# Another order of the first layer's steps on three engines, and ten more idle products

## The chip, the cores and the metric

The kernel runs on the 8 cores of one Trainium2 chip. Each core computes on its own: no core sends to another. The metric is the time of the slowest core in microseconds (us), measured on the device; the profile is of one execution and shows every core.

## The reference, cut to what matters

Input `x` has 32 batches of 128 tokens with 128 features, and a context of the same shape. Four blocks follow each other, each adding to `x`:

```
x = x + attention0(layernorm(x), context)      # 16 heads of 8, softmax over 128 keys
x = x + ffn0(layernorm(x))                     # 8-bit fake quantisation, scale = max |.| over ALL tokens
x = x + attention1(layernorm(x), context)      # the same with a mask
x = x + moe(layernorm(x))                      # 16 experts, 4 per token, and a shared one
```

The scale of `ffn0` is a maximum over all 32 batches. So every core runs the first attention for all 32 batches, its own four first, and everything after for its own four only.

## The kernel before, in words

The kernel is written with a program per engine and semaphores between them; the order of instructions on each engine is written out by hand. The change touches the first layer alone, `layer(0)`, which is one loop over steps `s` from -12 to 36 on each engine. In step `s` an engine works on several batches at once: batch `s` has its scores and row maxima made, batch `s - 3` (called `t_` in the code, `TL` is 3) its exponentials, batch `s - 4` (`o`) its product with the values, batch `s - 5` its output projection and residual. Batches come in chunks of four; the steps from -9 to -6 and from 0 to 28 also make one "piece" of a later chunk's operands (K, V, the transposed x called XT, Q, in this order, K where `s` is 3 modulo 4).

The parts of a step, with the lines at which the profile shows them:

- `scores(b, half)`, L581, TensorE: two 32-row matmuls into two PSUM banks. From batch 3 on both halves use banks 0 and 1 (`max_bank`), so `scores(b, 1)` waits for `maxima(b, 0)` and `scores(b + 1, 0)` for `maxima(b, 1)`.
- `maxima(b, half)`, L970, VectorE: a reduction of 1024 columns for each half.
- `turn_maxima(b)`, L612, TensorE, then `keep_maxima(b)`, L819, ScalarE, then `store_maxima(b)`, L826: a DMA from ScalarE's queue, which puts the maxima as one row into QDW. `scores_T(b, 0)` waits for its landing.
- `scores_T(b, g)`, L600, TensorE, g from 0 to 3: 512 columns into bank 2 or 3, by turns; each waits for the exponential of two before. `probs(b, g)`, L813, ScalarE: the exponential of one such bank into PT.
- `product_v(b)`, L627, TensorE: 32 matmuls of 25 columns of weights, placed in four column tiles. Its first half waits for `probs(b, 1)`, its second for `probs(b, 3)`. `keep_out_T(b)`, L832, ScalarE; `turn_out(b)`, L639, TensorE; `invert(b)`, L948, and `scale_out(b)`, L955, VectorE; `turn_normed(b)`, L649, TensorE; `keep_out_F(b)`, L837, ScalarE; `project_out(b)`, L653, TensorE; `residual(b)`, L978, VectorE.
- `piece(c, p)`: K is L548, V L553, XT L544, Q L557 on TensorE; `keep_piece` on ScalarE (L789, L797, L778); for K and Q `make_low`, L931, VectorE, for which the next piece waits. `spread_k(c)`, L941: four VectorE copies for each chunk.
- `stats_in`, `stats_out` (L135) and `chunk_max` (L991), VectorE: statistics for the layer norms.
- `warm(n)`, L1163, TensorE: n idle products of ones that nobody reads.

SyncE's queue holds the loads of the context and of x, and stores and loads of the rearranged K and Q; GpSimd normalises, adds biases and splits the experts' weights.

Of the kernel before, what the change touches and what calls it, by code (L numbers as in the profile page):

```python
# [28 lines left out]
P = 128  # L29
# [7 lines left out]
CB = 4  # L37
# [41 lines left out]
def build(nc, x, ctxT, w, consts, outT):  # L79
    ds = bass.ds  # L80
    with ExitStack() as top:
# [49 lines left out]
        bank = [PS[:, n * 512:(n + 1) * 512] for n in range(8)]  # L131
# [79 lines left out]
        K_PIECE, V_PIECE, XT_PIECE, Q_PIECE = range(4)  # L211
# [4 lines left out]
        WARM_AFTER_DOWN, WARM_STEP, WARM_TAIL, WARM_HEAD = 17, 1, 2, 2  # L216
        WARM_MAXIMA, WARM_ROW, WARM_QUANT = 24, 1, 2
        WARM_END = {1: 1, 2: 3, 3: 6, 4: 3}

        def layer(L):  # L220

# [5 lines left out]
            nb = B if first else OB  # L227
            chunks = nb // CB
# [28 lines left out]
            def load_x(eng, n):  # L257
                eng.dma_start(X[:, CB * n:CB * (n + 1), :],
                              x[CB * n:CB * (n + 1)].rearrange("b s d -> s b d")).then_inc(x_in[n], 16)
# [20 lines left out]
            with ExitStack() as own:  # L280
# [44 lines left out]
                def alive(b):  # L325
                    return 0 <= b < nb
# [12 lines left out]
                with nc.Block() as block:  # L339
# [191 lines left out]
                    def _(pe):  # L531
# [150 lines left out]
                        for s in range(START, LAST if first else START):  # L682
                            t_, o = s - TL, s - TL - 1
                            if alive(s):
                                scores(s, 0)
                            if s == 0:
                                pe.wait_ge(otz, 1)
                            if s == 1:
                                turn_biases()
                            elif 0 <= s < TL:  # L690
                                warm(WARM_FILL, bank[4][:, 3 * P:4 * P])
                            if s == LAST - 1:
                                warm(WARM_END[3], bank[5][:, 0:P])
                            if alive(o):
                                product_v(o)
                            if alive(s - 1):
                                turn_maxima(s - 1)
                            if alive(o - 1):
                                turn_normed(o - 1)
                            if alive(t_):  # L700
                                scores_T(t_, 1)
                                scores_T(t_, 2)
                            if alive(s):
                                scores(s, 1)
                            if 0 < s < TL:
                                warm(WARM_FILL, bank[4][:, 3 * P:4 * P])
                            if s == LAST - 2:
                                warm(WARM_END[2], bank[5][:, 0:P])
                            if s == LAST - 1:
                                warm(WARM_END[4], bank[5][:, 0:P])  # L710
                            if alive(o):
                                turn_out(o)
                            for c, p in at_step.get(s, []):
                                if c < 2 or p in (K_PIECE, Q_PIECE):
                                    piece(c, p)
                            if s in (-8, -7):
                                warm(WARM_PIECE)
                            if s == LAST - 3:
                                pe.wait_ge(kept, len(PIECES))
                                pe.wait_ge(low, len(LOWS))  # L720
                                warm(WARM_END[1], bank[5][:, 0:P])
                            if alive(o - 1):
                                project_out(o - 1)
                            if s == LAST - 1:

                                pe.wait_ge(maxed, 2 * nb)
                                pe.wait_ge(kept, len(PIECES))
                                pe.wait_ge(low, len(LOWS))
                                ffn_weights_tensor(pe)
                            if alive(t_):  # L730
                                scores_T(t_, 3)
                            for c, p in at_step.get(s, []):
                                if c >= 2 and p in (V_PIECE, XT_PIECE):
                                    piece(c, p)
                            if alive(t_ + 1):
                                scores_T(t_ + 1, 0)
                        for s in range(START, START if first else LAST):
                            t_, o = s - TL, s - TL - 1
                            if alive(s):
# [31 lines left out]
                    def _(act):  # L771
# [89 lines left out]
                        for s in range(START, LAST if first else START):  # L861
                            t_, o = s - TL, s - TL - 1
                            if s in X_BY_ACT:
                                load_x(act, 2 + X_BY_ACT.index(s))
                            for c, p in at_step.get(s - 1, []):
                                if c >= 2 and p in (V_PIECE, XT_PIECE):
                                    keep_piece(c, p)
                            if alive(o):
                                keep_out_T(o)
                            if alive(s - 1):  # L870
                                keep_maxima(s - 1)
                            if alive(o - 1):
                                keep_out_F(o - 1)
                            if alive(t_):
                                probs(t_, 1)
                            if alive(s - 1):
                                store_maxima(s - 1)
                            if alive(t_):
                                probs(t_, 2)
                            for c, p in at_step.get(s, []):  # L880
                                if c < 2 or p == K_PIECE:
                                    keep_piece(c, p)
                            if s == 1:
                                act.wait_ge(biases_mm, 1)
                                nc.scalar.copy(BO[:, :, :], bank[7][:, 0:2 * D]).then_inc(biases_made, 1)
                                act.wait_ge(clips_in, 16 * len(clip_loads))
                                nc.scalar.activation(SIG[:, :], clips[:, :], ACT.Exp, scale=-1.0).then_inc(expd, 1)
                                spread_second_k()
                            if alive(t_):
                                probs(t_, 3)  # L890
                            if alive(t_ + 1):
                                probs(t_ + 1, 0)
                            for c, p in at_step.get(s, []):
                                if c >= 2 and p == Q_PIECE:
                                    keep_piece(c, p)
                        for s in range(START, START if first else LAST):
                            t_, o = s - TL, s - TL - 1
                            if alive(t_):
# [20 lines left out]
                    def _(dve):  # L919
# [96 lines left out]
                        for s in range(START, LAST if first else START):  # L1016
# [3 lines left out]
                                nc.vector.memset(bank[4][:, 0:2 * S], 0.0).then_inc(otz, 1)  # L1020
                            if alive(s):
                                maxima(s, 0)
                            for c in range(chunks - 1):
                                if s == min(4 * c + CB + TL + 7, LAST - 2):
                                    chunk_max(c)
                            if alive(o - 2) and o - 2 < nb - 2:
                                stats_out(o - 2)
                            for c in range(chunks + 1):
                                if c != 1 and s == (nb if c == chunks else 4 * c - 3 if c else -8):
                                    spread_k(c)  # L1030
                            for c, p in at_step.get(s - 1, []) if s > 0 else []:
                                if (c, p) in low_order:
                                    make_low(c, p)
                            if alive(s):
                                maxima(s, 1)
                            if alive(o):
                                dve.wait_ge(turned, o + 1)
                                invert(o)
                            if alive(o - 1):
                                residual(o - 1)  # L1040
                                if o - 1 >= nb - 2:
                                    stats_out(o - 1)
                            for b in stats_step.get(s, []):
                                stats_in(b)
                            if OB - 1 in stats_step.get(s, []):
                                dve.wait_ge(agg0, OB // 2)
                                normalise_own()
# [112 lines left out]
        def warm(matmuls, at=bank[7][:, 3 * P:4 * P]):  # L1160

            for _ in range(matmuls):
                nc.tensor.matmul(at, onesf[:, :], onesf[:, :], start=True, stop=True)  # L1163
# [760 lines left out]
```

## Time and profile before

| | us |
|---|---|
| Median of 3 runs (lowest, highest) | 292.87 (292.39, 296.58) |
| The profiled execution, its own time | 291.72 |
| Its span on core 0, the slowest (core 5 and core 7, the fastest) | 289.9 (285.1) |
| Mean granted clock of cores 0 to 7 (no time) | 0.982, 0.994, 0.987, 1.000, 1.000, 1.000, 0.994, 1.000 |
| TensorE busy on core 0 (share of the span) | 270.0 (93%) |
| VectorE busy | 222.8 (77%) |
| ScalarE busy | 186.0 (64%) |

A core's span goes from its first to its last instruction; the execution's own time is 1.8 us longer than the longest span. Matmuls are pipelined, so TensorE's busy share counts their latency too; where its speed matters, the time from one start to the next is read. PEclk is the share of full clock granted to TensorE: 1.00 is 2.4 GHz, 0.50 is 1.2 GHz.

### The profile page before, as it was taken

What the parts mean: (1) busy time and instruction counts of PE and PEld (TensorE: products, weight loads), DVE (VectorE), ACT (ScalarE), POOL (GpSimd) and SP (SyncE); (2) the same over time, 40 slices, a digit from 0 to 9 for tenths busy, and PEclk for the clock granted to TensorE, in tenths of its full rate; (3) what the DMA queues carried; (4) which work ended last, traced back from release to release, by engine and by line L of the source; (5) the groups of instructions that cost most, each with busy time, mean ns of one, the idle gap of its engine ahead of it and who ended that gap; (6) DMA issues with size and microseconds to landing.
All of it is one profiled execution on the core that took longest, in us unless ns stands there. A gap on an engine that the chain in (4) does not pass through costs nothing. (4 is left out here: it accounts for less than half of the span.)

```text
span 289.9 us, 6946 instructions; the slowest of 8 cores (285.1 to 289.9 us)
## 1 busy us (share of the span) xinstructions
PE 270.0 (93%) x2451; PEld 159.9 (55%) x2456; DVE 222.8 (77%) x467; ACT 186.0 (64%) x397; POOL 160.2 (55%) x220
## 2 busy tenths in 40 slices
PE   8798999999999999999999987879899898999995
PEld 8564464655555564565645784238773357644442
DVE  3597578989999989899898865999759216778673
ACT  6328567877878777877878547993231573556653
POOL 9179708069789796999192414983055002107771
PEclk9999589999999999999999999999999999999999
DMA  6766544546654655574420000000004000000000
GB/s 136 222 165 166 147 156 102 170 109 188 176 148 121 193 150 170 141 208 122 128 57 5 2 0 2 1 0 3 0 0 107 6 2 0 2 1 1 2 0 36
DMA packets 26004, 24.27 MB, mean 84 GB/s; under 512 B 4145, under 2 KB 23794, under 8 KB 25970
## 3 DMA queue, kind: packets, MB, share of 16 engines
q1 hardware_dynamic: 21072, 18.91, 24.4%
q0 software_dynamic: 1008, 3.34, 3.7%
q10 hardware_dynamic: 3890, 1.57, 2.3%
q8 instruction: 20, 0.33, 0.4%
q14 instruction: 14, 0.11, 0.2%
HBM read 16.33 MB, written 7.34 MB: 82 GB/s over the span
## 5 line engine op out<-in xcount | busy, mean ns | idle before, releaser
L970 DVE TENSOR_REDUCE M<-PS 128x8 bf16<-128x1024 f32 x72 | 87.5, 1221 | 16.5 <-PE PS L581 15.7
L813 ACT ACTIVATE PT<-PS 128x512 f32<-128x512 f32 x144 | 82.9, 594 | 15.9 <-PE PS L600 13.6
L600 PE MATMUL PS<-QDW,KPB 97*128 97x512 f16 x144 | 49.2, 391 | 2.1 <-ACT PT L813 1.2
L1163 PE MATMUL PS<-onesf 128*128 128x128 f32 x312 | 43.1, 286 | 1.4 <-DVE onesf L1151 1.1
L1163 PEld LDWEIGHTS PS<-onesf 128*128 128x128 f32 x312 | 39.3, 199 | 3.5 <-issue 2.3
L627 PE MATMUL PS<-PT,VR 128*25 128x128 f32 x1152 | 39.9, 280 | 0.1
L627 PEld LDWEIGHTS PS<-PT,VR 128*25 128x25 f32 x1152 | 29.3, 105 | 9.7 <-issue 9.0
L581 PE MATMUL PS<-KD,HL 32*128 32x512 f16 x144 | 28.6, 394 | 3.4 <-DVE M L970 1.8
L1619 POOL TENSOR_TENSOR HLE<-HE,HH 128x512 f16<-128x512 f32 x15 | 17.3, 1157 | 19.2 <-ACT HH L1735 19.1
L164 POOL TENSOR_TENSOR RSTD<-VAR,CONST 128x3 f32<-128x3 f32 (+2 forms) x5 | 3.9, 777 | 38.4 <-DVE VAR L159 37.4
L438 POOL TENSOR_SCALAR NWT<-STATS 128x4 f32<-128x4 f32 x14 | 2.8, 197 | 40.1 <-DVE STATS L135 40.1
L581 PEld LDWEIGHTS PS<-KD,HL 32*128 32x128 f16 x144 | 6.8, 91 | 32.5 <-DVE M L970 17.2
L832 ACT COPY OT<-PS 128x256 f32<-128x256 f32 x36 | 13.4, 372 | 16.5 <-PE PS L627 16.5
L600 PEld LDWEIGHTS PS<-QDW,KPB 97*128 97x128 f16 x144 | 15.9, 111 | 8.0 <-ACT PT L813 3.7
L948 DVE RECIPROCAL REC<-PS 128x16 f32<-128x16 f32 x36 | 9.0, 250 | 13.3 <-PE PS L639 13.2
L789 ACT ACTIVATE HL<-PS,packed 128x512 f16<-128x512 f32 x17 | 11.7, 689 | 9.7 <-PE PS L548 7.7
L135 DVE BATCH_NORM_STATS2 STATS<-X 128x6 f32<-128x256 f32 x34 | 14.2, 421 | 4.1 <-DMA X<-in_x 4.0
L1532 ACT ACTIVATE SL<-PS,SWX 128x512 f32<-128x512 f32 (+1 forms) x24 | 16.6, 754 | 0.5 <-remote 0.5
L639 PE MATMUL PS<-packed,OT 128*128 128x128 f32 x72 | 15.7, 300 | 0.2 <-ACT OT L832 0.2
L653 PEld LDWEIGHTS PS<-packed,OF 128*128 128x128 f32 x72 | 11.9, 191 | 6.4 <-issue 5.7
L1793 DVE TENSOR_TENSOR HU<-PS,SLE 128x512 f32<-128x512 f32 x17 | 11.5, 689 | 4.8 <-PE PS L1625 4.7
L439 POOL TENSOR_TENSOR NWT<-NWT,CONST 128x4 f32<-128x4 f32 x14 | 14.3, 1022 | 1.2
(223 smaller groups left out, 569.6 us busy)
## 6 DMA issues: line engine op xcount, KB each, us to landing
k_scratch<-HL SPq DMA_DIRECT2D x27, 128.0 KB, 3.1
q_scratch<-HL SPq DMA_DIRECT2D x27, 128.0 KB, 2.8
KPB<-k_scratch SPq DMA_DIRECT2D x9, 384.0 KB
QDW<-q_scratch SPq DMA_DIRECT2D x36, 96.0 KB
CX<-in_ctxT SPq DMA_DIRECT2D x9, 256.0 KB, 4.5
X<-in_x SPq DMA_DIRECT2D x6, 256.0 KB, 4.8
w_raw<-in_w POOLq DMA_DIRECT2D x6, 256.0 KB, 4.2
w_raw<-in_w POOLq DMA_DIRECT2D x3, 320.0 KB, 3.9
```

Of the source, the lines that this page charges most:

```text
L135: return nc.vector.bn_stats(STATS[:, which, b:b + 2, :].rearrange("p j s -> p (j s)"), X[:, b:b + 2, :].rearrange("p j d -> p d j"))
L439: link(nc.gpsimd.tensor_tensor(r, v, CONST[:, 1, :], ALU.pow))
L581: ins = nc.tensor.matmul(bank[at + k], HL[rows, u, q_hi, tok], KD[rows, u, :, tok], start=first, stop=True, tile_position=(rows.start, 0))
L600: nc.tensor.matmul(bank[2 + g % 2], KP[u][0:MROW + 1, g, tok], QD[u][0:MROW + 1, g, :, tok], start=first, stop=True).then_inc(st_mm, 1)
L627: ins = nc.tensor.matmul(bank[4][32 * c:32 * c + VS, half * S:(half + 1) * S], values[:, start:start + VS], PT[:, b % 2, n // HG, n % HG * ...
L639: ins = nc.tensor.transpose(bank[6][:, half * S:(half + 1) * S], OT[:, b % 2, half * S:(half + 1) * S], identf)
L813: nc.scalar.activation(PT[:, b % 2, g, :], bank[2 + g % 2], ACT.Exp, scale=SCALE).then_inc(exped, 1)
L832: nc.scalar.copy(OT[:, b % 2, :], bank[4][:, 0:2 * S]).then_inc(ot_kept, 1)
L970: nc.vector.tensor_reduce(M[:, b % 2, 2 * HG * half:2 * HG * (half + 1)], PS[:, at:at + 1024].rearrange("p (h t) -> p h t", t=S), AX.X, AL ...
L1163: nc.tensor.matmul(at, onesf[:, :], onesf[:, :], start=True, stop=True)
L1532: nc.scalar.activation(SL[0:rows, m % RING, :], bank[m % 2][0:rows, :], ACT.Silu, scale=SWX[0:rows, i:i + 1]).then_inc(silu, 1)
L1619: return engine.tensor_tensor(HL[:, j % SLOTS, :], hidden(j), HH[:, j % SLOTS, :], ALU.subtract)
```

## The change

Within each step of the first layer's loop the same operations stand in another order on TensorE, ScalarE and VectorE; nothing is computed differently. On TensorE `scores_T(t_, 0)` moves from the end of the step before to right behind `scores(s, 0)`, `scores_T(t_, 2)` behind `scores(s, 1)`, `turn_maxima` behind `turn_normed` and `scores_T(t_, 1)`, and all pieces stand ahead of `project_out`. On ScalarE the fourth exponential `probs(b, 3)` and the keeping of a piece move to the start of the next step, and `store_maxima(b)` moves from step b + 1 to the early part of step b + 2 (from batch 3 on). On VectorE `spread_k` comes a step later, `chunk_max` a step earlier, `stats_in` moves between the two maxima from step 4 on, and `stats_out` behind `invert`, a step later. Ten idle products are added: six at the end of step 2, four behind `scores(3, 1)`.

```
+        WARM_FIRST, WARM_SECOND = 6, 4
 # TensorE, step s
+                            if alive(t_):
+                                scores_T(t_, 0)
                             if alive(o):
                                 product_v(o)
-                            if alive(s - 1):
-                                turn_maxima(s - 1)
                             if alive(o - 1):
                                 turn_normed(o - 1)
                             if alive(t_):
                                 scores_T(t_, 1)
-                                scores_T(t_, 2)
+                            if alive(s - 1):
+                                turn_maxima(s - 1)
                             if alive(s):
                                 scores(s, 1)
+                            if s == TL:
+                                warm(WARM_SECOND, bank[4][:, 3 * P:4 * P])
+                            if alive(t_):
+                                scores_T(t_, 2)
...
                             for c, p in at_step.get(s, []):
-                                if c < 2 or p in (K_PIECE, Q_PIECE):
-                                    piece(c, p)
+                                piece(c, p)
...
+                            if s == TL - 1:
+                                warm(WARM_FIRST, bank[4][:, 3 * P:4 * P])
                             if alive(t_):
                                 scores_T(t_, 3)
-                            for c, p in at_step.get(s, []):
-                                if c >= 2 and p in (V_PIECE, XT_PIECE):
-                                    piece(c, p)
-                            if alive(t_ + 1):
-                                scores_T(t_ + 1, 0)
 # ScalarE, step s
+                            if alive(t_ - 1):
+                                probs(t_ - 1, 3)
                             for c, p in at_step.get(s - 1, []):
-                                if c >= 2 and p in (V_PIECE, XT_PIECE):
+                                if c >= 2:
                                     keep_piece(c, p)
+                            if alive(t_):
+                                probs(t_, 0)
+                            if s > TL + 1 and alive(s - 2):
+                                store_maxima(s - 2)
                             if alive(o):
                                 keep_out_T(o)
                             if alive(s - 1):
                                 keep_maxima(s - 1)
+                                if s <= TL:
+                                    store_maxima(s - 1)
                             if alive(o - 1):
                                 keep_out_F(o - 1)
-                            if alive(t_):
-                                probs(t_, 1)
-                            if alive(s - 1):
-                                store_maxima(s - 1)
-                            if alive(t_):
-                                probs(t_, 2)
...
                             if alive(t_):
-                                probs(t_, 3)
-                            if alive(t_ + 1):
-                                probs(t_ + 1, 0)
+                                probs(t_, 1)
+                                probs(t_, 2)
 # VectorE, step s
-                            for c in range(chunks - 1):
-                                if s == min(4 * c + CB + TL + 7, LAST - 2):
-                                    chunk_max(c)
-                            if alive(o - 2) and o - 2 < nb - 2:
-                                stats_out(o - 2)
                             for c in range(chunks + 1):
-                                if c != 1 and s == (nb if c == chunks else 4 * c - 3 if c else -8):
+                                if c != 1 and s == (nb if c == chunks else 4 * c - 2 if c else -8):
                                     spread_k(c)
...
+                            if s >= CB:
+                                for b in stats_step.get(s, []):
+                                    stats_in(b)
+                            for c in range(chunks - 1):
+                                if s == min(4 * c + CB + TL + 6, LAST - 2):
+                                    chunk_max(c)
+                            if s > nb and alive(o - 2) and o - 2 < nb - 2:
+                                stats_out(o - 2)
                             if alive(s):
                                 maxima(s, 1)
...
+                            if s <= nb and alive(o - 3):
+                                stats_out(o - 3)
                             if alive(o - 1):
                                 residual(o - 1)
```

## Rows read from the trace of the kernel before

**Rows 1.** Cores: span of each and its mean granted clock.
```profile
core 0: 289.9 us, clock 0.982
...
core 4: 286.4 us, clock 1.000
...
core 7: 285.1 us, clock 1.000
```
**Rows 2.** Windows of core 0, busy by engine, PEclk, DMA share.
```profile
30.00:38.00 8.00, 7.95 (x54) 4.36 (x54) 3.56 (x5) 3.73 (x9) 4.59 (x6) 0.50 0.54 141
```
**Rows 3.** Timeline of core 0, TensorE, step 3: start, us, idle before.
```profile
27.25 0.39 PE L600 MATMUL PS<-QDW,KPB 97*128 97x512 f16 x1 [1.02 <-ACT PT L813]
```
**Rows 4.** Timeline of core 0, TensorE, steps 15 (K piece) and 16 (V piece).
```profile
81.15 0.39 PE L581 MATMUL PS<-KD,HL 32*128 32x512 f16 x2
...
83.97 1.10 PE L548 MATMUL PS<-CX,packed 128*128 128x512 f32 x2
...
85.65 0.39 PE L581 MATMUL PS<-KD,HL 32*128 32x512 f16 x2
85.97 1.07 PE L627 MATMUL PS<-PT,VR 128*25 128x128 f32 x32
86.86 0.22 PE L612 MATMUL PS<-packedb,M 128*16 128x128 bf16 x1
87.01 0.33 PE L649 MATMUL PS<-packed,OQ 128*128 128x128 f32 x1
87.18 0.60 PE L600 MATMUL PS<-QDW,KPB 97*128 97x512 f16 x2
87.71 0.39 PE L581 MATMUL PS<-KD,HL 32*128 32x512 f16 x2
88.03 0.44 PE L639 MATMUL PS<-packed,OT 128*128 128x128 f32 x2
...
89.95 0.39 PE L581 MATMUL PS<-KD,HL 32*128 32x512 f16 x2
```
**Rows 5.** Timeline of core 0, TensorE, starts of steps 18 and 19.
```profile
94.24 0.39 PE L581 MATMUL PS<-KD,HL 32*128 32x512 f16 x2 [0.39 <-DVE M L970]
...
98.50 0.39 PE L581 MATMUL PS<-KD,HL 32*128 32x512 f16 x2
```
**Rows 6.** Timeline of core 0, VectorE, step 15 and the two maxima of step 17.
```profile
83.13 0.74 DVE L931 SCALAR_TENSOR_TENSOR HL<-PS,packed,HL 128x512 f16<-128x512 f32 x1
...
90.45 1.22 DVE L970 TENSOR_REDUCE M<-PS 128x8 bf16<-128x1024 f32 x1 [0.52 <-PE PS L581]
...
92.97 1.22 DVE L970 TENSOR_REDUCE M<-PS 128x8 bf16<-128x1024 f32 x1
```
**Rows 7.** Groups by line, VectorE, window 51.2 to 120.9; busy, mean, idle before.
```profile
L970 DVE TENSOR_REDUCE M<-PS 128x8 bf16<-128x1024 f32 x32 | 39.1, 1220 | 4.5 <-PE PS L581 4.0
```
**Rows 8.** Timeline of core 0, TensorE, step 33.
```profile
156.33 0.39 PE L600 MATMUL PS<-QDW,KPB 97*128 97x512 f16 x1 [0.21 <-ACT PT L813]
156.65 1.07 PE L627 MATMUL PS<-PT,VR 128*25 128x128 f32 x32
157.66 0.33 PE L649 MATMUL PS<-packed,OQ 128*128 128x128 f32 x1
```
**Rows 9.** Timeline of core 1, TensorE, second layer.
```profile
223.60 0.38 PE L600 MATMUL PS<-QDW,KPB 97*128 97x512 f16 x1
223.91 0.22 PE L612 MATMUL PS<-packedb,M 128*16 128x128 bf16 x1
```
**Rows 10.** Tile MT: its DMA's issue in step 16, and all landings.
```profile
87.67 0.51 ACTq L826 DMA_DIRECT2D QDW<-MT  x1
...
DMA to landing us min/median/max: 1.6/2.6/5.3
```
**Rows 11.** The costliest groups of the page, ScalarE's exponentials.
```profile
L813 ACT ACTIVATE PT<-PS 128x512 f32<-128x512 f32 x144 | 82.9, 594 | 15.9 <-PE PS L600 13.6
```
**Rows 12.** Timeline of core 0, ScalarE, step 17: the V piece kept.
```profile
90.55 0.64 ACT L797 COPY VR<-PS 128x512 f32<-128x512 f32 x1
```

More of the change, by code:

```diff
@@ L871, in _ @@
                                 keep_maxima(s - 1)
+                                if s <= TL:
+                                    store_maxima(s - 1)
                             if alive(o - 1):
                                 keep_out_F(o - 1)
-                            if alive(t_):
-                                probs(t_, 1)
-                            if alive(s - 1):
-                                store_maxima(s - 1)
-                            if alive(t_):
-                                probs(t_, 2)
                             for c, p in at_step.get(s, []):
-                                if c < 2 or p == K_PIECE:
+                                if c < 2:
                                     keep_piece(c, p)
@@ L889, in _ @@
                             if alive(t_):
-                                probs(t_, 3)
-                            if alive(t_ + 1):
-                                probs(t_ + 1, 0)
-                            for c, p in at_step.get(s, []):
-                                if c >= 2 and p == Q_PIECE:
-                                    keep_piece(c, p)
+                                probs(t_, 1)
+                                probs(t_, 2)
                         for s in range(START, START if first else LAST):
@@ L1042, in _ @@
                                     stats_out(o - 1)
-                            for b in stats_step.get(s, []):
-                                stats_in(b)
+                            if s < CB:
+                                for b in stats_step.get(s, []):
+                                    stats_in(b)
                             if OB - 1 in stats_step.get(s, []):
```

## The prediction

> **What bounds the kernel now.** I read the cores first. Core 0 has 289.9 us at a mean clock of 0.982, core 4 has 286.4 and core 7 has 285.1 at full clock [rows 1]. The cores don't wait for each other, so the slowest one sets the time, and its lost clock is part of it. The windows of core 0 place the loss: from 30 to 38 us, in steps 3 to 5, TensorE runs at 0.50, which is 1.2 GHz, with 7.95 of 8 us busy, so all its work takes twice as long [rows 2]. Ahead of that it stood: in step 3 it waited 1.02 us for the exponential of `scores_T(0, 0)`, with `scores(3, 1)` queued behind the waiting instruction [rows 3].
>
> The second view is TensorE's timeline in the steady steps. Read by starts, it has one matmul group behind the other: step 16 goes from 85.65 to 89.95, that is 4.30 us, with no idle time on any row [rows 4]. Step 15 takes 4.50 (81.15 to 85.65) and step 18 4.26 (94.24 to 98.50) [rows 4, 5]. Step 17 takes 4.29 (89.95 to 94.24) although its piece is the short one; at its end TensorE stands 0.39 us for VectorE's second maxima [rows 4, 5]. Four steps make 17.35 us. VectorE's view says why: in step 17 it has so much between its two maxima that they start 2.52 us apart [rows 6]. Otherwise VectorE waits for `scores`, 4.5 us in 16 steps [rows 7]. So three steps in four are TensorE's, one is VectorE's, and both have little to spare.
>
> **TensorE's new order, term by term.** The same matmuls run, but what follows what sets the start-to-start times.
> - `scores_T(t_, 0)` now stands between `scores` and `product_v`. A 600 ahead of a 627 takes 0.32 (156.33 to 156.65) [rows 8]. As the second of a pair it took 0.21: the pair took 0.53 (87.18 to 87.71), and the one ahead of the 581 0.32 of that [rows 4, 8]. That is +0.11.
> - `product_v` to `turn_maxima` to `turn_normed` took 0.89 + 0.15 = 1.04 [rows 4]. Without 612 between, 627 to 649 takes 1.01 [rows 8]: -0.03.
> - Then came 600, 600, 581 in 0.53 [rows 4]. Now it is 600, 612, 581: 0.31 for the first [rows 9] and, for the second, the 0.15 that 612 takes ahead of 649 [rows 4], so 0.46: -0.07.
> - `scores_T(t_, 2)` now stands between 581 and 639. What follows a 581 comes 0.32 later (85.65 to 85.97, 87.71 to 88.03) [rows 4]; the 600 adds about 0.21 as above: +0.21.
>
> The sum is +0.22 us of TensorE in each step. Those groups alternate between 32-row, 25-column and full matmuls; the new order changes kind seven times in a step, the old five, and each change costs 0.1 more than none (0.32 against 0.21). The rule for this stands in the Trainium skill, TensorEngine Tiling (Array Packing), Key Properties: changing the tiling mode drains TensorE. It speaks against this change; going only by the number of matmuls, which doesn't change, the term would be 0, and by that rule, the trace agrees.
>
> **What the new order gives back.** In step 15 the K piece starts 0.45 after `turn_out` (83.52 is 0.32 behind the 581; 83.97) where 0.27 is the usual distance, as the Q piece's `make_low` ends only at 83.87 (83.13 + 0.74) [rows 4, 6]. It now comes ahead of `stats_in`, so -0.18. In step 17 `spread_k` and `stats_out` leave the place between the maxima, and `stats_in` and `chunk_max`, shorter together, come in; the later `scores(s, 1)` also gives VectorE 0.2 more room there. So the 0.39 goes. Four steps then take 4.53 (K), 4.52 (V), 4.12 (XT) and 4.48 (Q), 17.65 against 17.35: **+0.3 per chunk**. Six chunks between steps 4 and 28 make +1.8. In steps 29 and 30, without a piece, VectorE sets the step, and its second maxima come 0.2 later with `scores(s, 1)`: +0.4. **Together +2.2 us.** Bounds: -3.4 if the distances don't grow (then 0.39 + 0.18 are won in each of six chunks), +4.7 if 612 ahead of 581 costs 0.1 more than the 0.15 taken, in 25 steps.
>
> **ScalarE and its DMA.** `probs(b, 3)` now starts a step with `product_v`'s second half behind it. `scores_T(b, 3)` starts 0.31 ahead of the step, its exponential is over 0.7 us into it (0.594 each [rows 11]), and the second half of `product_v` would start at about 1.0 (0.32 + 0.32 + half of 0.89): hidden by 0.3. If that cover is gone, the excess is paid in each step. Four exponentials and the piece's 0.64 [rows 11, 12] are 3.0 us of ScalarE's step and leave 1.4 for three small copies. The pieces of K and Q are kept, and so stored by SyncE's queue, 1 to 1.5 us later; the loads behind them are asked for three steps later, so nothing.
>
> `store_maxima` was issued 2.02 us into step b + 1 (87.67 against 85.65) [rows 4, 10] and needed at the end of step b + 2: 6 us. Now it is issued about 1.3 us into step b + 2 (exponential 0.59, piece 0.64 [rows 11, 12]) and needed 0.32 us into step b + 3: **about 3.5 us**, 3.1 in an XT step. Landings take 1.6 to 5.3 us, median 2.6 [rows 10]. So the median is covered by 0.9, the longest is not, by 1.8. Behind the waiting `scores_T(t_, 0)` stand `product_v` and `scores(s, 1)`, so each excess is paid in full. I take two late ones of 0.4 us, **+0.8 us**; bounds 0 and 4.
>
> **Clock and idle products.** Ten of them cost about 0.11 each. The six stand where the next is `scores(3, 0)`, which was not waiting, the four where TensorE waits for ScalarE anyway. In return the 1.02 us stand [rows 3] is no longer ahead of `scores(3, 1)`. I take **+0.3** (0 to 1.1). Filling the stand should keep the clock at 2.4 GHz in steps 3 to 5. What this is worth: core 0 without its loss would be like core 4 or core 7, so 3.5 to 4.8 us [rows 1], I take **-4.1**; the lower bound of the gain is 0.
>
> **The sum.** Core 0: 289.9 - 4.1 + 2.2 + 0.8 + 0.3 = 289.1. Core 4, which had no loss: 286.4 + 3.3 = 289.7. The slowest is then near 289.4. The profiled execution's own time was 1.8 over its span (291.72), so **291.2**. The median of the runs shown is 292.87, 0.4% above that execution; I put this down to more lost clock in them, which would go too, and don't add it. I predict **291.0 us**.
>
> **Rivals.**
> - *VectorE's balance counts in full* (chance 0.14). The distances on TensorE turn out as in the old pairs. VectorE's 4.5 us of waiting in 16 steps [rows 7] is the most that can be won there, some 0.28 per step; half of it over 28 steps is 4 us. Core 4: 286.4 - 4 + 0.5 = 282.9, a time of 284.7. Against it: the rows for 600 before 627 and before 612 [rows 8, 9].
> - *The distances cost half as much and no DMA is late* (0.12): 286.4 + 1 = 287.4, a time of 289.2.
> - *The clock falls on some core all the same* (0.18). The landing waits of the first steps leave TensorE standing again. The time is then 291.2 + 4.1 = 295.3. For it: four of eight cores show a mean clock under 1.000 (the table), so little separates the two.
> - *Slower: late landings in each step* (0.07). If the row of maxima lands 3.9 us or more after its issue in most steps, `scores_T(t_, 0)` becomes the bound, at 0.4 us times 28 steps = 11 us: 302. It decides from a slack of 3.5 us. Against it: the median of 2.6. For it: the longest of 5.3, and the issue now comes closer behind the loads of KPB and the stores of Q.
> - *My forecast* (0.49): 289.5 to 293.
>
> **Range and chances.** The range 286.5 to 295.5 leaves out most of the first rival and all of the fourth, about 2 in 10. A difference under 2% is about what a measurement of this kernel can't tell from no change; 2% faster is 287.0, slower 298.7. Faster: 0.15, the first rival and the edge of the second. Slower: 0.07, the fourth. Same: 0.78.
>
> **What would show it.** Right: the granted clock is 1.00 on all cores; no start-to-start distance changes but those named; 600 ahead of 627 at 0.31 to 0.32; V steps of 4.5 us; XT steps of 4.1; no TensorE idle time put down to VectorE's maxima in XT steps; a few waits of L600 for `QDW<-MT`. Wrong: V steps of 4.3 or less, VectorE's idle time under 0.1 per step, waits of L600 for that DMA in most steps, or of `product_v` for ScalarE, or windows from 26 to 40 us at 0.50.

## The result and the profile after

The changed kernel took **302.88 us** (median of 5 runs, 299.72 to 305.11) against 292.87 of the kernel before (5 runs beside it): a ratio of 1.031, 95% interval 1.025 to 1.036. It is slower. The forecast was 291.0 with a range to 295.5.

The profiled execution took 304.03 us. Some executions, this one too, count as slow, as the cores of one die run longer at a lower clock or the time is well above the kernel's fastest; medians here are of all executions, ratios and intervals of the fast ones alone. I read core 5, at full clock on both sides, and core 0 only where the clock itself is the matter. The cores of after (span, mean granted clock):

```profile
core 0: 301.5 us, clock 0.976
core 1: 298.5 us, clock 0.994
core 2: 299.3 us, clock 0.994
core 3: 302.2 us, clock 0.982
core 4: 299.6 us, clock 0.989
core 5: 295.9 us, clock 1.000
core 6: 293.0 us, clock 0.999
core 7: 295.0 us, clock 1.000
```

Core 5 had 285.1 us before, as core 7 [rows 1], so 10.8 us were lost with no clock lost. `scores_T` is now L601, `probs` L815, the maxima's store L828. The costliest groups of the page (core 3; busy, mean ns of one, idle just before and what ended most of it) name the wait at once:

```profile
L970 DVE TENSOR_REDUCE M<-PS 128x8 bf16<-128x1024 f32 x72 | 87.6, 1223 | 25.5 <-PE PS L582 22.8
L815 ACT ACTIVATE PT<-PS 128x512 f32<-128x512 f32 x144 | 81.5, 590 | 31.4 <-PE PS L601 30.2
L601 PE MATMUL PS<-QDW,KPB 97*128 97x512 f16 x144 | 55.9, 393 | 10.2 <-DMA QDW<-MT 10.0
```

On core 3 TensorE stands 10.0 us ahead of `scores_T` for the landing of the row of maxima. ScalarE and VectorE, behind it in the chain, stand longer than before: 31.4 us where the exponentials had 15.9 [rows 11]. Over the cores these waits sum to 7.0, 6.8, 9.1, 10.0, 7.8, 6.1, 2.7 and 5.9 us. In the kernel before, core 0 waited so once, for 0.2 us, and no core for more than 1.3. The timeline of core 5 of after, TensorE, shows where (start, us, idle before in brackets). It is the first `scores_T` of a step each time, ten times on this core, three of them here:

```profile
40.53 0.38 PE L601 MATMUL PS<-QDW,KPB 97*128 97x512 f16 x1 [1.09 <-DMA QDW<-MT]
50.05 0.38 PE L601 MATMUL PS<-QDW,KPB 97*128 97x512 f16 x1 [0.58 <-DMA QDW<-MT]
...
105.31 0.38 PE L601 MATMUL PS<-QDW,KPB 97*128 97x512 f16 x1 [1.32 <-DMA QDW<-MT]
```

By stages, core 5, read by the starts of VectorE's maxima and of the first QX (us):

| | before | after | experiment 1 |
|---|---|---|---|
| to the first maxima | 15.1 | 15.5 | 15.8 |
| steps 0 to 8 | 31.7 | 34.1 | 32.9 |
| step 8 to the second maxima of step 31 | 101.0 | 106.9 | 101.5 |
| to the first QX of the feed-forward block | 21.8 | 24.0 | 24.0 |
| the rest | 115.5 | 115.5 | 115.5 |

The 10.8 us are 0.4 + 2.4 + 5.9 + 2.1. The last of these, behind the steady steps, is none of the terms of the forecast.

### The profile page after: what moved, and what is told of

Same layout as the page of the kernel before. It is cut to its first block and busy times, and to the rows that moved or that the text cites. A ratio compares the mean times of both kernels' runs of the same rounds, so it can differ in the third digit from the quotient of the medians.

```text
span 302.2 us, 6991 instructions; the slowest of 8 cores (293.0 to 302.2 us)
## 1 busy us (share of the span) xinstructions
PE 276.1 (91%) x2476; PEld 163.3 (54%) x2476; DVE 226.0 (75%) x467; ACT 185.8 (61%) x397; POOL 160.2 (53%) x220
## 5 line engine op out<-in xcount | busy, mean ns | idle before, releaser
L815 ACT ACTIVATE PT<-PS 128x512 f32<-128x512 f32 x144 | 81.5, 590 | 31.4 <-PE PS L601 30.2
L601 PE MATMUL PS<-QDW,KPB 97*128 97x512 f16 x144 | 55.9, 393 | 10.2 <-DMA QDW<-MT 10.0
L1169 PE MATMUL PS<-onesf 128*128 128x128 f32 x332 | 45.9, 287 | 1.4 <-DVE onesf L1157 1.1
L1169 PEld LDWEIGHTS PS<-onesf 128*128 128x128 f32 x332 | 41.9, 200 | 4.2 <-issue 3.0
L628 PE MATMUL PS<-PT,VR 128*25 128x128 f32 x1152 | 41.2, 285 | 0.1
L628 PEld LDWEIGHTS PS<-PT,VR 128*25 128x25 f32 x1152 | 30.0, 107 | 9.8 <-issue 8.9
L601 PEld LDWEIGHTS PS<-QDW,KPB 97*128 97x128 f16 x144 | 15.8, 111 | 25.9 <-issue 19.0
L821 ACT ACTIVATE MT<-PS 16x128 f16<-16x128 f32 x36 | 9.5, 265 | 15.1 <-PE PS L613 15.0
L135 DVE BATCH_NORM_STATS2 STATS<-X 128x6 f32<-128x256 f32 x34 | 13.5, 402 | 3.9 <-DMA X<-in_x 3.9
L1741 ACT CAST HH<-HE 128x512 f16<-128x512 f32 x16 | 9.8, 615 | 8.0 <-DVE HE L1808 7.9
```

The source lines that it names most:

```text
L135: return nc.vector.bn_stats(STATS[:, which, b:b + 2, :].rearrange("p j s -> p (j s)"), X[:, b:b + 2, :].rearrange("p j d -> p d j"))
L601: nc.tensor.matmul(bank[2 + g % 2], KP[u][0:MROW + 1, g, tok], QD[u][0:MROW + 1, g, :, tok], start=first, stop=True).then_inc(st_mm, 1)
L628: ins = nc.tensor.matmul(bank[4][32 * c:32 * c + VS, half * S:(half + 1) * S], values[:, start:start + VS], PT[:, b % 2, n // HG, n % HG * ...
L815: nc.scalar.activation(PT[:, b % 2, g, :], bank[2 + g % 2], ACT.Exp, scale=SCALE).then_inc(exped, 1)
```

## The experiments

My theory A: the store of the maxima, issued one place later in the chain, lands too late in many steps; this is most of the loss. Rival B: TensorE's new order and ScalarE's dependencies cost more than read, whatever the store does. Rival C: the ten idle products or VectorE's order make it.

**1. The change with the store at its old place.** Kernel after, with

```
-  if s > TL + 1 and alive(s - 2):
-      store_maxima(s - 2)            # behind probs(t_, 0)
...
+  if alive(s - 1):
+      store_maxima(s - 1)            # between probs(t_, 1) and probs(t_, 2)
```

> The changed kernel, with one thing put back: store_maxima(b) is issued in step b + 1 again, between probs(t_, 1) and probs(t_, 2). Theory A (the time went into TensorE's waits for the landing of the maxima's row, and into clock that is lost behind such waits): TensorE's waits for QDW<-MT fall from 3 to 10 us per core to under 1, no core shows half clock in the steady steps, and the time falls by 7 to 10 us, to 293 to 296, a ratio to the kernel before of 1.00 to 1.01. Theory B (the new order of the matmuls and of ScalarE's work costs the time itself): the waits go, but others take their place, and the time stays above 299.

Measured: 293.94 us, ratio to before 1.003 (0.9996 to 1.007). The waits are gone (one of 0.3 us on each of two cores), all clocks are 0.998 to 1.000, and the spans are 288.5 to 291.0. So the store's place makes 8.9 of the 10.0 us between the medians, and B isn't what made the kernel slower than before (what the new orders do cost is in experiment 7). The store is now asked for 6.1 us (XT step) to 6.5 us ahead of its use. The landings, 1.6/2.8/5.4 us on core 5 (least, median, most), are only somewhat shorter: medians of 2.4 to 2.8 us over the cores, against 2.6 to 3.1 in the changed kernel.

**2. The late store alone.** Kernel before, with

```
+  if s > TL + 1 and alive(s - 2):
+      store_maxima(s - 2)            # at the start of step b + 2
...
-  if alive(s - 1):
+  if s <= TL and alive(s - 1):
       store_maxima(s - 1)
```

> The kernel before, with one thing changed: from batch 3 on store_maxima(b) is issued early in step b + 2, as in the changed kernel, in the old order of all else. scores_T(b, 0) is needed at the end of step b + 2 there, some 3 us later. Theory A: landing waits of 5 to 10 us per core appear in the old order too, some cores lose clock in the steady steps, and the time is 299 to 304. Theory B: under 1 us of waits, 292 to 294.

Measured: 304.35 us (298.82 to 315.66, 5 runs), ratio 1.022 (1.013 to 1.030); the ratio rests on two executions, of 298.82 and 300.60 us. The slack is nearly that of the change, 3.3 to 4.3 us in the steps with a piece. In the profiled execution, of 311.16 us, the waits sum to 3.0 to 13.6 us over the cores and mean clocks fall to 0.950 to 1.000. So the late store alone makes most of the loss, without any of the rest (1.022 of the change's 1.031). One on core 5 and one on core 3, timeline of TensorE:

```profile
100.64 0.38 PE L600 MATMUL PS<-QDW,KPB 97*128 97x512 f16 x1 [2.52 <-DMA QDW<-MT]
...
56.67 0.59 PE L600 MATMUL PS<-QDW,KPB 97*128 97x512 f16 x1 [3.54 <-DMA QDW<-MT]
```

**3. VectorE's order alone.** Kernel before, with `stats_in`, `chunk_max` and `stats_out` moved as in the change and `spread_k` a step later (`4 * c - 3` to `4 * c - 2`).

> The kernel before with VectorE's new order alone. By the steps of the prediction the 0.39 us of waiting in the XT steps and the 0.18 of the K steps go, and nothing is paid on TensorE: steps of 4.3, 4.3, 3.9 and 4.3, 16.8 us for four against 17.35 to 17.58, so 3 to 4 us less. Against it stands a cost seen in the changed kernel's trace: the spread of the last K piece (L941, step 32) takes 3.58 us there, not 1.13, beside GpSimd's splitting of weights, which came later because stats_out is a step later; if that is VectorE's order alone, it shows here too and takes 2 us back. Time 289 to 292. If the balance is worth nothing: 292 to 294.

Measured: 292.4 us, ratio 1.000 (0.996 to 1.004), just above what I expected. The steps tell more than the total: four of them take 16.65 us (4.26, 4.29, 3.84, 4.26) where they took 17.35 or 17.58. From step 4 to the second maxima of step 31 core 5 takes 113.65 us against 117.84, so it wins 4.2. Then it gives back 3.4 us in the stretch behind them; and single landing waits in the first steps, up to 4.4 us in all on core 6, come on top. In the stretch behind, the last `spread_k` takes 3.81 us. Timeline of core 5 of this kernel, VectorE and GpSimd:

```profile
148.97 3.81 DVE L941 TENSOR_SCALAR KD<-HL,packed 128x512 f16<-128x512 f16 x4
...
148.85 1.04 POOL L475 CAST experts_hi<-w_raw 128x1024 f16<-128x1024 f32 x1
149.96 2.14 POOL L477 TENSOR_TENSOR experts_lo<-w_raw,experts_hi 128x1024 f16<-128x1024 f32 x1
```

The four copies took 1.13 us in the kernel before, where GpSimd's split of the experts' weights was over ahead of them. As `stats_out` comes a step later, GpSimd normalises a step later, and the split behind it in its queue slides onto the copies. The clock is part of the 3.4 us: TensorE stands 2.21 us behind the copies, and then runs at half clock for a while, on this core and six others. Windows of core 5 of this kernel:

```profile
153.00:158.00 5.00, 4.33 (x42) 2.69 (x43) 3.79 (x16) 2.44 (x6) 2.54 (x8) 0.66 0.00 0
```

Core 1, the one that keeps its clock there, takes 24.17 us for the stretch where core 5 takes 25.26.

**4. The ten idle products alone.** Kernel before, with `WARM_FIRST, WARM_SECOND = 6, 4` and the two calls of `warm`.

> The kernel before with the ten idle products alone. Each is two matmul records of 0.11 us, so they are 2.2 us of TensorE, not 1.1: six of them (1.3 us) in the path at the end of step 2, the four partly beside a wait. If they keep the clock up, all eight cores show 1.00 from 26 to 40 us and step 3 begins within 0.1 us of the same time on all, 1.1 us later than the fastest cores now; the slowest core loses its 3 to 4 us of half clock, and the time is 289.5 to 292. If they don't, some core shows 0.50 there again, and the time is 293 to 295.

Measured: 291.57 us, ratio 0.995 (0.990 to 0.999). The clock is 0.999 or 1.000 on all cores but core 4 (0.993), which first waited 1.0 us for the row of batch 0, and spans are 286.8 to 288.2 on the others. Steps 0 to 4 take 16.15 us on six of them where core 5 and core 7 took 14.9 before: the fastest cores pay 1.3 us, and the slowest ones win. So rival C falls for the products, as with experiment 3 (ratio 1.000) for VectorE's order.

**5. VectorE's order, with GpSimd's last split a step earlier.** Experiment 3, and

```
-  if s == 8 * n + 4 * half + 10:
+  if s == 8 * n + 4 * half + 10 - (n == 2 and half == 1):
       split_weights(...)
```

> The kernel before with VectorE's new order, and GpSimd's last split_weights one step earlier (29, ahead of normalise_out, which waits for statistics that now come a step later). Theory: GpSimd's CAST and TENSOR_TENSOR of the split (3.2 us) lay over VectorE's last spread of K and drew it from 1.13 to 3.8 us. With the split earlier the spread takes 1.13 again, the stretch from the last maxima of step 31 to the first QX falls from 24.2 to 26.5 us back to about 21.9, and the 4 us won in the steps stay: 288 to 290, ratio 0.985 to 0.99. If the stretch is long for another reason (stats_out or the later chunk's maximum), it stays above 24 and the time near 292.

Measured: **287.17 us** (285.93 to 289.19), ratio 0.982 (0.977 to 0.987), faster than both kernels by more than the interval; whether it is by 2% isn't settled. Of the 3.4 us at the tail 3.2 are back (22.03 against 25.26), and the copies take what they took before:

```profile
146.72 1.13 DVE L941 TENSOR_SCALAR KD<-HL,packed 128x512 f16<-128x512 f16 x4
```

Steady steps are unchanged from experiment 3 (33.3 us for eight). Cores 4 and 6 still lost clock (0.986, 0.994).

**6. Experiment 5 with the ten idle products.**

> The same as the run with VectorE's order and the earlier split, and the ten idle products. They took 0.5% off the kernel before by keeping the clock up in steps 3 to 8, while adding 0.5 to 1.9 us to a core that loses no clock. Here they should do the same: 286.5 to 288.5, ratio 0.975 to 0.985, all cores within 2 us of each other. If the gains don't add up, because the steps are shorter and VectorE's work fills them, it is as the run without them.

Measured: 289.47 us (287.31 to 302.66, 6 runs), ratio 0.987 (0.981 to 0.993), above what I expected. Seven spans are 282.0 to 283.9; core 1 has 288.4, with a landing wait of 1.6 us and a mean clock of 0.988. What the products are worth here isn't settled, as the interval overlaps that of experiment 5.

**7. The change with the old store and the earlier split.** Experiment 1 with the line of experiment 5. Against experiment 6 it differs in TensorE's and ScalarE's order alone.

> The changed kernel with store_maxima issued a step earlier (as in the first experiment) and GpSimd's last split a step earlier. That takes away both of the losses that the trace names: the landing waits and the long spread. The stretch after step 31 falls from 23.95 to about 21.9; the time is 2 us under that of the first experiment, 291 to 292, ratio 0.99 to 1.00. What is then left against the same kernel in TensorE's and ScalarE's old order is the price of the new order: 0.7 us in each four steps, 4 us in all.

Measured: 291.58 us (290.43 to 293.59, 12 runs), ratio 0.998 (0.994 to 1.001), all clocks 1.000, spans 287.2 to 289.1. Against experiment 1 the tail falls from 23.95 to 22.62 us and `spread_k` from 3.58 to 1.13. Against experiment 6 four steps take 17.37 instead of 16.65. So the new order on TensorE and ScalarE costs 0.7 us in four steps, some 5 in all, and just about eats what VectorE's order gave. No run took these two apart; the distances on TensorE, below, account for the size. The stretch behind the steps stays 0.7 us above the 21.9 expected.

**8. Experiment 6 with half the idle products** (`WARM_FIRST, WARM_SECOND = 3, 2`).

> The kernel with VectorE's new order, the earlier split and five idle products in place of ten (three at the end of step 2, two behind scores(3, 1)). If five are enough to keep the clock, all cores show 1.00 and the time is 0.7 to 1 us under that with ten; if not, one or more cores lose clock between 26 and 45 us and the slowest core is 2 to 4 us longer.

Measured: 288.25 us (285.06 to 313.95, 6 runs), ratio 0.981 (0.975 to 0.987). It lies between experiments 5 and 6 and its interval overlaps both: inconclusive. Two cores still had 0.994.

**9. The late store, one place earlier.** Kernel after, with `store_maxima(s - 2)` moved from behind `probs(t_, 0)` to the top of the step, ahead of `probs(t_ - 1, 3)`.

> The changed kernel with store_maxima(b) at the very top of ScalarE's step b + 2, ahead of probs(t_ - 1, 3) and the piece, about 1.2 us earlier than in the change. From the issue to the need this gives about 4.7 us, between the change's 3.6 and the 6.4 of the early store. Theory (the loss is the part of each landing time that is longer than this slack): with landings of 1.6 to 6.7 us and most under 4, TensorE's waits for QDW<-MT fall to 0.5 to 3 us per core, some two or three waits each, and the time lies between 294 and 299. If the waits depend not on the slack but on the place of the store among the other DMAs, they stay at 3 to 10 us per core and the time above 299.

Measured: 293.87 us, ratio 1.004 (1.001 to 1.006), better than I expected. My expectation had the slack as 4.7 us. Read from the trace it is 5.8 across an XT step and 6.2 otherwise: the store is issued about 1 us ahead of TensorE's start of the step (core 5, issued at 91.42, used 0.32 behind the start at 96.85). Two cores still waited (2.1 us once, 0.4 us in two waits); landings went up to 8.7 us on core 3. So the loss isn't tied to step b + 2; 2 us more of slack take nearly all of it away. They do it in two ways, as the landings change with the place too: of the rows of batches 3 to 31 on the eight cores 31 took more than 4 us to land, against 55 in the changed kernel.

## Why the prediction was wrong, step by step

**The step that failed is the size of the landing term: it had two late rows of 0.4 us, +0.8, where a core waited 6.9 us on average.** The slack was right. It was forecast as 3.5 us, 3.1 in an XT step, and there was even a little more. Core 5, ScalarE's queue and TensorE, step 17 of after:

```profile
91.46 0.52 ACTq L828 DMA_DIRECT2D QDW<-MT  x1
...
90.71 0.39 PE L582 MATMUL PS<-KD,HL 32*128 32x512 f16 x2
91.03 0.39 PE L601 MATMUL PS<-QDW,KPB 97*128 97x512 f16 x1
91.35 1.07 PE L628 MATMUL PS<-PT,VR 128*25 128x128 f32 x32
92.35 0.33 PE L650 MATMUL PS<-packed,OQ 128*128 128x128 f32 x1
92.52 0.38 PE L601 MATMUL PS<-QDW,KPB 97*128 97x512 f16 x1
92.83 0.22 PE L613 MATMUL PS<-packedb,M 128*16 128x128 bf16 x1
92.98 0.39 PE L582 MATMUL PS<-KD,HL 32*128 32x512 f16 x2
93.30 0.39 PE L601 MATMUL PS<-QDW,KPB 97*128 97x512 f16 x1
...
94.72 0.39 PE L582 MATMUL PS<-KD,HL 32*128 32x512 f16 x2
95.04 0.39 PE L601 MATMUL PS<-QDW,KPB 97*128 97x512 f16 x1
```

The store goes at 91.46 and its row is used at 95.04: 3.58 us in this XT step, and 4.05 in step 16. Only behind the last piece, where the steps are shorter, is it 3.0, for the rows of batches 29 and 30.

What was wrong is the landings. The forecast took them as the trace of before has them [rows 10], though each row is now asked for at another moment. With those landings its +0.8 comes out: of the rows of batches 3 to 31 on the eight cores, 232 in all, 10 would be later than the slack that the change leaves at their step, by 6.7 us together, 0.8 us per core. So a closer count in the trace of before would not have helped. With the landings of after, 55 rows are too late, by 52 us. The landing of a batch's row moved on all cores in the same direction (us, least and most of the eight cores):

| row of | before | after |
|---|---|---|
| batch 4 | 2.4 to 5.7 | 1.7 |
| batch 5 | 1.6 to 1.9 | 4.3 to 6.6 |
| batch 17 | 1.7 to 2.6 | 3.7 to 6.0 |
| batch 29 | 1.6 to 1.7 | 2.5 to 4.4 |

Medians of all rows hide it: over the cores 2.3 to 2.7 before, 2.6 to 3.1 after. Tile MT of core 5, the row of batch 17 alone, before and after:

```profile
DMA to landing us min/median/max: 2.2/2.2/2.2
...
DMA to landing us min/median/max: 5.3/5.3/5.3
```

The queues of SyncE and ScalarE, core 5 of after, show what stood ahead of this row:

```profile
99.68 0.48 SPq L416 DMA_DIRECT2D WR<-in_w_gate  x1
...
99.92 0.51 ACTq L828 DMA_DIRECT2D QDW<-MT  x1
```

The row of 4 KB is asked for 0.24 us behind a load of 128 KB, which also took 5.3 us to land. In after 101 of the 232 rows are asked for so close to the issue of a load of context, x or weights (at most 1 us behind it or 0.3 us ahead); they landed after 3.85 us on average, the others after 2.58. In before there were 33 such rows, with 3.63 us, and the others had 2.43. So the change put the store's new place beside the loads three times as often. That fits all the traces, but no run moved the loads alone: this cause of the long landings is argued, not shown. Of the 50 waits, 19 end at the start of a V step, 11 each at that of a K and a Q step, 2 at that of an XT step and 7 in steps without a piece.

**The bound, 4 us, was too low too.** The waits alone passed it on seven of the eight cores, and it had no term for what a wait does to the clock. Windows of core 0 of after (busy of the engines, granted clock, DMA share, GB/s):

```profile
26.00:32.00 6.00, 5.30 (x54) 2.78 (x53) 4.75 (x6) 3.71 (x8) 5.37 (x11) 1.00 0.68 176
32.00:40.00 8.00, 6.61 (x68) 3.94 (x67) 6.35 (x11) 5.92 (x14) 1.88 (x3) 1.00 0.76 208
40.00:50.00 10.00, 9.54 (x86) 4.37 (x86) 5.51 (x12) 4.56 (x11) 7.16 (x13) 0.66 0.18 51
50.00:60.00 10.00, 8.32 (x63) 5.11 (x62) 5.43 (x9) 4.97 (x12) 0.00 (x0) 0.76 0.70 191
```

Its two longest waits, in the timeline of the same core:

```profile
40.46 0.38 PE L601 MATMUL PS<-QDW,KPB 97*128 97x512 f16 x1 [1.85 <-DMA QDW<-MT]
...
54.09 0.38 PE L601 MATMUL PS<-QDW,KPB 97*128 97x512 f16 x1 [1.68 <-DMA QDW<-MT]
```

From 26 to 40 us the clock is at 2.4 GHz, where it stood at half before [rows 2]: the idle products did there what the forecast said. Right behind the 1.85 us stand the stretch has a mean of 0.66, and behind the next one 0.76; the steps there, 6 and 8, took 8.8 and 8.6 us instead of 4.4. So the 4.1 us kept ahead were lost again further on: core 0 ran 10.2 us at half clock in the loop before the change, and 13.6 us after it. Cores 1 to 4 lost clock in the same way, each within 1.6 us of the end of a wait of 1.5 to 3.2 us. A long wait isn't enough for it, though: core 7 stood 2.33 us and core 6 1.69 us at the same place and kept 2.4 GHz. In each of the other four executions some cores have mean clocks under 0.995 too. The rival "the clock falls on some core all the same" and the slow rival both came true, in one chain, where I had priced each by itself.

**The slow rival** named the cause, the place and nearly the time (302), and even that the issue comes closer behind loads. I gave it 0.07, with a median of 2.6 as the evidence against. It was wrong in "most steps": one step in six was enough, with longer waits. That its sum, 0.4 us times 28, comes so near the time is therefore in part luck. Experiments 1 and 9 bound its point of decision: a slack of 3.6 to 4 us costs some 9 us, 5.8 to 6.2 nearly nothing, 6.1 to 6.5 nothing; between 4 and 5.8 nothing was run.

**TensorE's distances were right.** `scores_T` ahead of `product_v` takes 0.32 (91.03 to 91.35), as in [rows 8]; ahead of `turn_maxima` 0.31, as in [rows 9]; `product_v` to `turn_normed` 1.00; `turn_maxima` to `scores` 0.15; the `scores_T` behind `scores` starts 0.32 later. The Trainium skill, TensorEngine Tiling (Array Packing), Key Properties, says that changing the tiling mode drains TensorE; these distances agree with it. Going only by the count of matmuls would have missed 0.7 us in four steps. With the waits away, experiment 1 gives 4.44 (K), 4.47 (V), 4.02 (XT) and 4.44 (Q), 17.37 us, where the forecast had 17.65 (4.53, 4.52, 4.12, 4.48), and 3.99 in steps 29 and 30 where it had 3.97. Before, four steps took 17.35 or, with the longer XT steps 13 and 21, 17.58. Over the sixteen steps from 8 to 24 that is 69.50 against 69.86 us, so the +1.8 for six chunks was about -0.5, an error of 2.3 us in size. The XT step's stand is gone, as forecast. One slip in the sum had no weight: with core 4 at 289.7 the slowest core of the forecast is 289.7, not 289.4.

**"VectorE's balance counts in full"** was worth what the rival said, 4.2 us over 28 steps in experiment 3, but only with the old order on TensorE. The two parts of the change pull against each other, and together give nothing.

**The idle products** were mis-sized. The forecast had 0.11 each. In after, core 5:

```profile
25.02 1.50 PE L1169 MATMUL PS<-onesf 128*128 128x128 f32 x12
26.45 0.39 PE L582 MATMUL PS<-KD,HL 32*128 32x512 f16 x2
```

Six products are 12 records and move the next `scores` by 1.43 us, 0.24 each. The whole change takes 15.94 us from step 0 to step 4 on each of the eight cores (15.93 on one), 1.1 more than core 5 took before; the cores of before took 14.67 to 16.92.

**The tail was missed.** Nothing in the forecast looked at what comes behind step 31. There, core 5 of after:

```profile
159.45 3.58 DVE L941 TENSOR_SCALAR KD<-HL,packed 128x512 f16<-128x512 f16 x4
...
159.11 1.04 POOL L476 CAST experts_hi<-w_raw 128x1024 f16<-128x1024 f32 x1
160.23 2.13 POOL L478 TENSOR_TENSOR experts_lo<-w_raw,experts_hi 128x1024 f16<-128x1024 f32 x1
...
163.92 0.33 PE L650 MATMUL PS<-packed,OQ 128*128 128x128 f32 x1 [1.02 <-DVE OQ L955]
```

`spread_k` takes 2.45 us more than in the kernel before; part of it is covered and TensorE stands 1.02 us. The earlier split of experiment 7 gives back 1.33 of the 2.1 us; the other 0.8 is left when only the orders differ from before. The forecast followed the moved `stats_out` on VectorE, but not to GpSimd, which waits for it.

## What to carry to other kernels

Where a transfer's issue moves, its landings move too: those of the old place say little of the new one. List which other transfers are issued near the new place in each step; if a load stands just ahead, set the longest landings seen beside such loads against the slack that is left, and price every excess, with the clock that TensorE may lose behind it. A median below the slack says no more than that half of them are covered. Where a step moves on one engine, follow it to the engines that wait for it and read what their queues then lie beside, to the end of the stage. And test the parts of a bundle alone: here one part won 4 us, one ate it, and one lost 9; with a single line moved the winning part alone beats both kernels (287.17 us).

## What the runs showed of the hardware

- Short VectorE copies beside long GpSimd operations lose far more than a share. The four copies of `spread_k` took 1.13 us with GpSimd idle and 3.58 to 3.81 us beside a cast of 1.04 and a subtraction of 2.13 us. One of the copies lasted 2.3 us in experiment 3, about as long as the subtraction, which took 2.14 where it takes 2.13 without them. The Trainium skill, SBUF — State Buffer, Who interferes with whom, says that the two engines share one pair of ports, and that the one that takes it first can hold it for a whole instruction while the other is blocked; the runs agree with it.
- The row of maxima, 4 KB, landed after 1.6 to 8.7 us, with medians of 2.3 to 3.2 us over the cores and kernels. How long a batch's row took changed on all cores when its issue moved by some us (batch 29: 1.6 to 1.7 us before, 2.5 to 4.4 after).
- Behind single waits of 1.5 to 3.2 us TensorE's granted clock fell from 2.4 to 1.2 GHz on five of the eight cores of after, and stayed at 2.4 on a core that had stood 2.33 us.
- An idle product of 128x128x128 in f32 is two matmul records and about 0.24 us.
